# Attention b: a weight's scales loaded and multiplied in two halves of their buffer

**Profile.** How to read it: one execution, slowest core, us unless ns; L and a number is a source line. 1 busy time by engine, 2 the same in 40 slices (tenths; PEclk the granted TensorE clock), 3 DMA queues, 4 the chain that set the end, 5 groups by cost and what they waited for, 6 DMA issues and landing times. The chain is left out here.

```text
span 3008.3 us, 44588 instructions
## 1 busy us (share of the span) xinstructions
PE 2774.8 (92%) x15405; PEld 2355.8 (78%) x15405; DVE 1878.6 (62%) x3808; ACT 1386.1 (46%) x3375; POOL 706.0 (23%) x660
## 2 busy tenths in 40 slices
PE   6899899999989975999589999999999999998999
PEld 5787787778878764888477888888888888886887
DVE  6777677666767756442366667676666666665432
ACT  5566556556655645331244444444444444443321
POOL 2455455545555530000211101010101010000000
PEclk8999999999999995999789999999999999998999
DMA  4222112222221114000202202020202020003000
GB/s 170 86 85 74 68 63 78 76 73 84 72 77 64 43 50 182 1 1 1 67 1 50 57 1 57 1 57 1 57 1 57 1 57 1 1 1 116 15 18 25
DMA packets 73005, 149.44 MB, mean 50 GB/s; under 512 B 6304, under 2 KB 39632, under 8 KB 72528
## 3 DMA queue, kind: packets, MB, share of 16 engines
q1 hardware_dynamic: 72784, 146.59, 15.4%
HBM read 125.33 MB, written 21.23 MB: 49 GB/s over the span
## 5 line engine op out<-in xcount | busy, mean ns | idle before, releaser
L1639 ACT ACTIVATE ab_prob<-psum,ab_ng 128x512 f32<-128x512 f32 x256 | 176.3, 689 | 220.2 <-DVE ab_ng L1733 216.9
L1645 ACT ACTIVATE ab_pt_hi<-psum 128x512 fp32r<-128x512 f32 x256 | 139.5, 596 | 186.7 <-PE psum L1525 186.3
L84 PE MATMUL psum<-ab_xt_hi,ab_w_hi 128*128 128x512 f32 x512 | 205.1, 401 | 13.6 <-issue 5.6
L1460 POOL TENSOR_TENSOR ab_w_lo<-ab_w_raw,ab_w_hi 128x1024 fp32r<-128x1024 f32 x16 | 40.2, 2513 | 733.1 <-ACT ab_w_hi L1615 733.1
L84 PE MATMUL psum<-ab_xt_hi,ab_w_lo 128*128 128x512 f32 x512 | 204.0, 398 | 0.0
L84 PE MATMUL psum<-ab_xt_lo,ab_w_hi 128*128 128x512 f32 x512 | 203.0, 396 | 0.0
L1456 POOL TENSOR_TENSOR ab_w_raw<-ab_w_raw,ab_w_sc 128x1024 f32<-128x1024 f32 x32 | 77.5, 2422 | 519.0 <-DMA ab_w_sc<-in_wq_scales 347.0
L709 POOL TENSOR_SCALAR aa_prob<-aa_prob,aa_ri 128x128 f32<-128x128 f32 (+3 forms) x256 | 137.6, 549 | 261.4 <-DVE aa_ri L1212 261.1
L84 PE MATMUL psum<-aa_wq_hi,aa_xs 128*128 128x512 f32 x512 | 192.5, 420 | 5.8 <-DVE aa_wq_lo L1128 5.0
L1747 DVE TENSOR_TENSOR ab_pt_lo<-psum,ab_pt_hi 128x512 fp32r<-128x512 f32 x256 | 164.5, 683 | 48.6 <-ACT ab_pt_hi L1645 48.4
L1035 ACT ACTIVATE aa_prob<-psum,aa_mx 128x128 f32<-128x128 f32 (+3 forms) x256 | 132.7, 524 | 107.8 <-DVE aa_mx L1206 107.4
(11 more groups left out here) (249 smaller groups left out, 8723.1 us busy)
## 6 DMA issues: line engine op xcount, KB each, us to landing
aa_xs<-xt_dram SPq DMA_DIRECT2D x112, 512.0 KB, 3.9
w_dram<-wt_a SPq DMA_DIRECT2D x1, 8448.0 KB, 23.4
xt_dram<-aa_xs SPq DMA_DIRECT2D x16, 512.0 KB, 2.9
wt_b<-w_dram SPq DMA_DIRECT2D x9, 768.0 KB, 10.2
qz_raw<-in_w SPq DMA_DIRECT2D x2, 2816.0 KB, 18.9
aa_stage<-in_Wo SPq DMA_DIRECT2D x16, 256.0 KB, 2.6
ab_w_raw<-in_wq_codes SPq DMA_DIRECT2D x8, 512.0 KB, 3.6
ab_w_sc<-in_wq_scales SPq DMA_DIRECT2D x32, 128.0 KB, 5.9
```

What stands on the lines that cost most here:

```text
L84: ins = pe.matmul(out, lhs, rhs, start=fresh and n == 0, stop=n == len(terms) - 1, skip_group_check=True)
L1460: po.tensor_tensor(w2[1][:, n, :], w_raw[:, n, :], f32(w2[0][:, n, :]), ALU.subtract).then_inc(s_wlo_vo.sem)
L1639: ac.activation(prob[:, t % 2, :], b_sc[t % 2][:, :], ACT.Exp, bias=ng[:, t:t + 1], scale=SCALE, accum_out=rs[:, t:t + 1]).then_inc(s_exp.sem)
L1645: ac.activation(pt[0][:, :, t * P:(t + 1) * P], b_t[t % 2][:, :].rearrange("p (j t) -> p j t", j=TPB), ACT.Copy).then_inc(s_thi.sem)
```

**Starting point.**

| | us |
|---|---|
| time, median of 3 (lowest to highest) | 3011.68 (3010.56 to 3014.84) |
| the profiled execution, its own time | 3010.55 |
| its span in the profile | 3008.3 |
| TensorE busy | 2774.8 (92%) |
| VectorE busy | 1878.6 (62%) |
| ScalarE busy | 1386.1 (46%) |
| GpSimd busy | 706.0 (23%) |

**Reference program.**

```python
def _mxfp4_matmul(x, codes, scales, block_size=BLOCK):      # BLOCK = 32
    w = codes * jnp.repeat(scales, block_size, axis=0)
    return x @ w
...
q = _mxfp4_matmul(x, wq_codes, wq_scales) + bq               # 512 -> 16 heads x 128
k = _mxfp4_matmul(x, wk_codes, wk_scales) + bk
v = _mxfp4_matmul(x, wv_codes, wv_scales) + bv
...
scores = jnp.einsum('bqhd,bkhd->bhqk', q, k) / jnp.sqrt(jnp.float32(HEAD_DIM))
attn = jax.nn.softmax(scores, axis=-1)
out = jnp.einsum('bhqk,bkhd->bqhd', attn, v).reshape(B, S, NUM_HEADS * HEAD_DIM)
return _mxfp4_matmul(out, wo_codes, wo_scales) + bo          # 16 x 128 -> 512
```

**Modification.** The buffer `w_sc` is used as two halves of 512 columns. Each half has its own four transfers, of half the size, and its own semaphore; the product is made in two instructions. SyncE issues a half as soon as the same half of the weight before has been multiplied. ScalarE and VectorE wait for the second half's product.

```diff
--- before.py
+++ after.py
@@ -1392,12 +1392,12 @@
         turn = {u: i for i, u in enumerate(uses)}
         passes = [(p, n) for p in range(PASSES) for n in range(4)]
         s_raw = [ph.tally(f"raw{n}", [(p,) for p in range(PASSES)], 16) for n in range(4)]
-        s_sc_in = ph.tally("sc_in", [(p, n, i) for p, n in passes for i in range(P // BLOCK)], 16)
+        s_sc_in = [ph.tally(f"sc_in{h}", [(p, n, i) for p, n in passes for i in range(P // BLOCK)], 16) for h in range(2)]
         s_bias = [ph.tally(f"bias{n}", [()], 16) for n in range(4)]
         s_bt = ph.tally("bt", [(n,) for n in range(3)])
         s_bcol = ph.tally("bcol", [()])
         s_bo = ph.tally("bo", [(i,) for i in range(TILES)])
-        s_mul = ph.tally("mul", passes)
+        s_mul = ph.tally("mul", [(p, n, h) for p, n in passes for h in range(2)])
         s_whi = ph.tally("whi", passes)
         s_wlo_qk = ph.tally("wlo_qk", [(p, n) for p, n in passes if n < 2])
         s_wlo_vo = ph.tally("wlo_vo", [(p, n) for p, n in passes if n >= 2])
@@ -1406,6 +1406,9 @@
         s_s, s_mx, s_ng, s_exp, s_ri, s_norm, s_tp, s_thi, s_t = (
             ph.tally(n, rows4) for n in ("s", "mx", "ng", "exp", "ri", "norm", "tp", "thi", "t"))
         s_pv, s_ohi, s_olo = (ph.tally(n, steps) for n in ("pv", "ohi", "olo"))
+
+        def half(h):
+            return slice(h * KC * PW // 2, (h + 1) * KC * PW // 2)
 
         def of(s):
             return s // STEPS, s // PAIR % B, s % PAIR
@@ -1431,15 +1434,17 @@
                         codes = codes[:, p * PAIR:(p + 1) * PAIR, :] if w == "wo" else codes[:, :, p * PW:(p + 1) * PW]
                         sp.wait_ge(lo.sem, lo.at(p - 1, n))
                         sp.dma_start(w_raw[:, n, :].rearrange("p (k n) -> p k n", k=k), codes).then_inc(s_raw[n].sem, 16)
-                        sp.wait_ge(s_mul.sem, s_mul.at(p, n) - 1)
-                        if p == 1 and n == 0:
-                            sp.wait_ge(norm.s_tr.sem, norm.s_tr.at(TILES - 1))
-                        sc = w_sc[:, :].rearrange("p (k n) -> p k n", k=k)
-                        for i in range(P // BLOCK):
-                            v = a[w + "_scales"].rearrange("(k q) n -> q k n", q=P // BLOCK)[i]
-                            v = v[p * PAIR:(p + 1) * PAIR, :] if w == "wo" else v[:, p * PW:(p + 1) * PW]
-                            sp.dma_start(sc[i * BLOCK:(i + 1) * BLOCK],
-                                         v.partition_broadcast(BLOCK)).then_inc(s_sc_in.sem, 16)
+                        for h in range(2):
+                            sp.wait_ge(s_mul.sem, max(s_mul.at(p, n, h) - 2, 0))
+                            if p == 1 and n == 0 and h == 0:
+                                sp.wait_ge(norm.s_tr.sem, norm.s_tr.at(TILES - 1))
+                            sc = w_sc[:, half(h)].rearrange("p (k n) -> p k n", k=k // 2)
+                            for i in range(P // BLOCK):
+                                v = a[w + "_scales"].rearrange("(k q) n -> q k n", q=P // BLOCK)[i]
+                                v = v[p * PAIR:(p + 1) * PAIR, :] if w == "wo" else v[:, p * PW:(p + 1) * PW]
+                                v = v[h * k // 2:(h + 1) * k // 2]
+                                sp.dma_start(sc[i * BLOCK:(i + 1) * BLOCK],
+                                             v.partition_broadcast(BLOCK)).then_inc(s_sc_in[h].sem, 16)
 
                 for n, name in enumerate(("bq", "bk", "bv")):
                     sp.dma_start(rows[:, n, :], a[name].rearrange("(h d) -> h d", d=D)).then_inc(s_bias[n].sem, 16)
@@ -1452,8 +1457,10 @@
                 def scale(p):
                     for n in range(4):
                         po.wait_ge(s_raw[n].sem, s_raw[n].at(p))
-                        po.wait_ge(s_sc_in.sem, s_sc_in.at(p, n, P // BLOCK - 1))
-                        po.tensor_tensor(w_raw[:, n, :], w_raw[:, n, :], w_sc[:, :], ALU.mult).then_inc(s_mul.sem)
+                        for h in range(2):
+                            po.wait_ge(s_sc_in[h].sem, s_sc_in[h].at(p, n, P // BLOCK - 1))
+                            po.tensor_tensor(w_raw[:, n, half(h)], w_raw[:, n, half(h)], w_sc[:, half(h)],
+                                             ALU.mult).then_inc(s_mul.sem)
 
                 def low(p, n):
                     po.wait_ge(s_whi.sem, s_whi.at(p, n))
@@ -1608,7 +1615,7 @@
             @block.scalar
             def _(ac):
                 def high(p, n):
-                    ac.wait_ge(s_mul.sem, s_mul.at(p, n))
+                    ac.wait_ge(s_mul.sem, s_mul.at(p, n, 1))
                     if p > 0:
                         gone = (("q", p * STEPS - 1), ("k", p * STEPS - 1), ("v", p - 1, B - 1, 1), ("o", p - 1, B - 1, 3))[n]
                         ac.wait_ge(s_pj_mm.sem, s_pj_mm.at(*gone))
@@ -1765,7 +1772,7 @@
                 def normalise_ahead(s, t):
                     i = (s // PAIR + 1) * TPB + t
                     if t == 0:
-                        ve.wait_ge(s_mul.sem, s_mul.at(0, 3))
+                        ve.wait_ge(s_mul.sem, s_mul.at(0, 3, 1))
                     norm.normalise(ve, i, x_tile(g, i), xn_early)
 
                 def turn_ahead(s, t):
```

**After the run.** Change in run time: -0.45%.

| | us |
|---|---|
| before, median of 6 (lowest to highest) | 3011.12 (3009.79 to 3015.45) |
| with the change, median of 6 | 2998.08 (2996.21 to 3000.90) |
| ratio, 95% interval | 0.9955 (0.9942 to 0.9968) |
| the profiled execution with the change, its span | 3000.89, 2999.0 |

The account below looks back on a forecast made before the run. TensorE was taken to bound attention b's steady passes, so only the first pass could gain: wq 1.2, wk and wv 3 each, wo 2, together 9.2 us. 3011.7 minus 9.2 gave about 3002.5 us, range 2997 to 3009.

Parts of the forecast that it names:

- the 9.2 us that were added up: Attention b's first pass: wq gains about 1.2 us, wk and wv 3 each, wo about 2, all ahead of TensorE's restart.
- The steady passes gain nothing: Attention b's steady passes: TensorE is busy 395.20 of 400 us, so faster scaling is worth nothing there.
- A half loads while the other is loaded or multiplied: Attention b's first pass: with two halves, loading overlaps, so a weight takes about 7.5 us instead of 10.5.
- wv's term: Attention b's first pass: wv's share of the gain, 3 us.
- A half's product takes 1.2 us: GpSimd's scaling in attention b: a half's product takes about 1.2 us, half of 2.4.
- The four extra issues cost SyncE another 1.7 us: SyncE's load issues in attention b: four more per weight cost another 1.7 us.
- The scores don't become the limit: Attention b's first pass: scores move up only some 4 us, but already end at about 1470.2 and don't limit.
- The shift reaches the end: After TensorE's restart: the rest is bound by TensorE or chains beginning there, so the 9.2 us reach the end.
- The rival: First pass: each half takes a whole's 8.1 us, three rounds lose about 1 us each, about 3015 us; chance slower 0.03.

**Why the prediction was right, and where it was off.**

The main cause of the measured gain is that a weight's scales no longer wait for the product of the weight before, in the first pass of attention b, where TensorE has nothing else to do. In the trace all four weights are multiplied 11.29 us earlier (30.25 instead of 41.54 us after attention b's first DMA issue), TensorE's first matmul with wv comes 11.28 us earlier, and from that first issue to the end the kernel is 10.15 us shorter, 10.4 in a second profiled execution. The measured 13.0 us (9.6 to 17.5) agree with that, but about 3 us of them lie elsewhere. The time of 2998.1 us is 4.4 below the 3002.5 forecast: some 1 us of this is the overlap, which gave more than the 9.2 us that were added up, and the larger part was not foreseen and is not explained. The isolating runs: with whole loads and whole products, but a second buffer in the first pass, that matmul comes 32.55 us after attention b's first DMA issue, as good as the change's 32.70; with the halves kept and the overlap taken away it is 41.17, against 43.98 before.

- *The steady passes gain nothing, as TensorE is the bound there.* Nearly, but not nothing. TensorE is busy 396.13 of 400 us there with the change, against 395.20. Yet five of these passes took 762.3 to 762.7 us in the four profiled executions with halves in them, and 763.3 to 764.3 in the three with whole products. The step missed what GpSimd's product does to the other engines: VectorE's scaling of a softmax row, 0.49 us by itself, took 2.62 beside a whole product, and TensorE waited 0.73 us for it; such waits add up to 1.1 to 2.8 us over six passes with whole products, and to 0.4 at most with halves. The measured times say more than that 1 us: with the halves in the later passes alone the kernel ran 0.15% (0.05% to 0.24%) faster than the one before, and with halves in the first pass only it ran 4.6 us slower than with the whole change. In the profiled pair of these two, 4.25 us lie ahead of attention b, in untouched code that took 1433.5 to 1439.6 us in seven executions. That part of the 13.0 us stays open.
- *A half loads while the other is loaded or multiplied: about 7.5 us a weight instead of 10.5.* The mechanism held and the size was too small. A weight took 7.24 us (wk) and 6.53 (wv). wk gained 3.25 us for 3 forecast, wv 3.98 for 3, wo 2.44 for 2, wq 1.62 for 1.2. The sum of 9.2 us measured 11.29; wv's term was the most mis-sized. With whole loads into two buffers a weight took 5.1 to 6.6 us with the DMA engines busy 0.99 of the time: the loads' own floor lies below the 7.5 us that the prediction took.
- *A half's product takes 1.2 us.* It takes 1.26 to 1.30 us on GpSimd mostly, 1.48 once.
- *The four extra issues cost SyncE another 1.7 us.* They do (3.79 us for eight transfers of wq against 1.93 for four), but they no longer wait for a whole product, and little of the cost is left to see: with a second buffer and four issues a weight TensorE's matmul with wv came only 0.15 us sooner. The Trainium skill, "DMA: Bandwidth & Descriptors", section "Rules for kernel authors", advises to issue a DMA early and wait late so that its fixed cost overlaps; the trace agrees, with GpSimd's wait for wk's scales down from 8.15 us to 3.04 and 1.65. The same section says that transfers under 64 KB pay mostly overhead. Here the pieces went from 128 to 64 KB, the edge of that rule. With the halves but without the overlap, eight such pieces took 8.3, 8.8 and 5.5 us (wk, wv, wo) from the first issue to the second product, against 8.1, 8.1 and 4.7 for four pieces to theirs: halving cost the load itself 0.2 to 0.8 us.
- *The scores don't become the limit.* TensorE began them 5.3 us earlier after attention b's start instead of the 4 forecast, and still waited 3.63 us for wv's low part, down from 9.61. The 6.0 us less of waiting and the 5.3 us make the 11.3.
- *The shift reaches the end.* All but about one of the 11.3 us did: 10.15 are left at the end of the span. A second profiled execution of the change kept 10.4 of 10.5. In both, the steady passes added up to 1 us and the last pass lost about as much: in the last 20 us of attention b the granted clock was 0.83, against 0.91 in the kernel before.
- *The rival, that each half takes as long as a whole load and the kernel gets slower to 3015 us,* fell. With the halves but without the overlap, wk's first half was multiplied 4.7 us after its issue, not 8.1; with the change GpSimd's waits for halves are 0.7 to 3.0 us.

**What to carry to other kernels.**

A single staging buffer makes load and use strictly serial; two halves with a semaphore each gave the effect of a second buffer here (32.70 us to the restart against 32.55, and 43.98 before) and need no memory. It pays where nothing else covers the chain: here in one start-up of eight, found by the one long wait of the bounding engine behind it, although GpSimd's wait for the scales appears in every pass. When a gain is a few tenths of a per cent, compare traces from the start of the changed stage, as the untouched stages ahead of it scattered by 6 us, half as much as the gain; and compare them by stretches, as here a fall of the clock at the end of the stage hid a gain of 1 us in its middle. Look also at whether the profiled execution is a typical one of its kernel.

**What the runs showed of the hardware.**

VectorE and GpSimd held each other up. Where VectorE's subtraction for wq's low part (1.22 us by itself) began 0.03 us after a GpSimd product, it took 2.32 us, ending 1.09 us after the product did. TensorE began with wq 1.4 us later in attention b than before, off the chain that set the end; 1.1 us of that are this wait, and 0.3 came before it. These are the two lines in the timeline of the change:

```profile
1451.57 1.26 POOL L1462 TENSOR_TENSOR ab_w_raw<-ab_w_raw,ab_w_sc 128x512 f32<-128x512 f32 x1 [3.04 <-DMA ab_w_sc<-in_wk_scales]
1451.60 2.32 DVE L1716 TENSOR_TENSOR ab_w_lo<-ab_w_raw,ab_w_hi 128x1024 fp32r<-128x1024 f32 x1 [0.25 <-ACT ab_w_hi L1622]
```

In the second profile of the change it was the other way round: the subtraction began first and kept its 1.22 us, and the product, 0.11 us behind, took 2.25 us instead of 1.27:

```profile
1449.06 1.22 DVE L1716 TENSOR_TENSOR ab_w_lo<-ab_w_raw,ab_w_hi 128x1024 fp32r<-128x1024 f32 x1 [0.26 <-ACT ab_w_hi L1622]
```

```profile
1449.17 2.25 POOL L1462 TENSOR_TENSOR ab_w_raw<-ab_w_raw,ab_w_sc 128x512 f32<-128x512 f32 x1 [3.18 <-DMA ab_w_sc<-in_wk_scales]
```

The Trainium skill, "SBUF — State Buffer", section "Who interferes with whom", says that a VectorE instruction with two SBUF inputs contends with a GpSimd instruction that reads SBUF, and its section "Summary: rules for kernel authors" that the second to issue blocks until the first is through. Both cases agree: the second ended 1.09 and 1.14 us after the first, within 0.15 us of its own length.

The broadcast scales also move slowly: while wk's were loading in the kernel before, the DMA engines were busy 0.69 of the time at 80 GB/s (first line, the last two columns), and at 290 GB/s while the codes behind them moved (second line). Why was not tried.

```profile
1451.00:1455.00 4.00, 3.25 (x8) 2.61 (x9) 0.65 (x1) 0.00 (x0) 0.00 (x0) 0.50 0.69 80
1456.00:1458.00 2.00, 0.59 (x3) 0.16 (x1) 0.00 (x0) 0.00 (x0) 0.55 (x1) 1.00 0.94 290
```
